# Tanh gate, two more accumulating DMAs, constants by DMA, two load queues and a loop hint in a layer norm, graph and tropical feed-forward kernel

## What was changed

In prepare, ScalarE's queue loads the constant rows of the tropical stage's four operand tiles (they were memsets and copies in that stage); the gate's bias and all coefficients are halved. The norm stage no longer stores dx for the blocks of ScalarE, and stores only its odd rows for those of VectorE; its store program on SyncE is unrolled. The tropical stage loads its first tiles on two queues and gives TensorE's loop a back edge hint. In the feed-forward stage the gate is Tanh, and three things move: ccv is added to cvx by a DMA, the bias bd is added to x1 by a DMA, and the last tile's down products go feature by feature. The order of VectorE's operations changes.

```diff
@@ stage_prepare, ScalarE
+                one, nought = (io["sel"][0, k:k + 1, :].partition_broadcast(HALF - SEL) for k in range(2))
+                for x, row, last in ((s.vx, one, 0), (s.ax, one, 0), (s.awt, nought, PARTS), (s.vwt, nought, PARTS)):
...
+                        act.dma_start(flat, row[last:].to_broadcast(list(flat.shape))).then_inc(const_in, 16)
+                for n in range(2):
+                    for g in range(2):
+                        for p0 in (0, HALF):
+                            act.dma_start(s.awt[p0:p0 + SEL, n, :, g], io["sel"]).then_inc(const_in, 16)
+                            for k in range(2):
+                                act.dma_start(s.vwt[p0 + k:p0 + SEL:2, n, :, g], io["sel"][k::2, k::2])\
+                                    .then_inc(const_in, 16)
                 act.wait_ge(turned, 1)
@@ stage_norm, SyncE
+                    if i < A_BLOCKS:
+                        for c in range(DH):
+                            sp.dma_start(xT_to[:, c], xT[:, par, c]).then_inc(out[par], 16)
+                    else:
+                        sp.dma_start(xT_to, xT[:, par]).then_inc(out[par], 16)
+                        sp.wait_ge(dxT_done, i + 1)
+                        if i < V_BLOCK:
+                            sp.dma_start(dx_to, dxT[:, par]).then_inc(out[par], 16)
+                        else:
+                            sp.dma_start(dx_to[1::2], dxT[1::2, par]).then_inc(out[par], 16)
@@ stage_tropical
+                load_first(sp, vx, (0, 8), v_begin(0), VW, vx_in)
...
-                for x in (vx, ax):
-                    for p0 in (PAD, HALF + PAD):
-                        pool.memset(x[p0:p0 + PAD], 1.0).then_inc(pad_done, 1)
...
-                with pe.Fori(0, NC * SPANS) as i:
+                with nc.Fori(0, NC * SPANS, engines=(mybir.EngineType.PE,), hint_back_edge=True) as i:
                     span(i)
...
+                load_first(act, ax, (0, 8), 0, AW, ax_in)
+                load_first(act, vx, (8, NU - 1), v_begin(0), VW, vx_in)
+                load_first(act, ax, (8, NU - 1), 0, AW, ax_in)
@@ stage_ffn
-    ORDER = ("x_pair", "end_sum", "c_pair", "end_sub", "c_pair2", "end_mul", "c_merge2",
-             "x_6", "c_4", "x_chain", "c_5", "x_7", "c_6", "c_7")
+    ORDER = ("x_pair", "c_pair", "c_pair2", "c_merge2", "x_6", "c_4", "end_sub", "x_chain", "c_5", "end_mul",
+             "x_7", "c_6", "c_7")
@@ GpSimd
+                for i in range(NI):
                     for f in range(FT):
+                        if i > 0 or f > 0:
+                            add_last(i - (f == 0), (f - 1) % FT)
+                        pool.wait_ge(alu_done, done(i, f, "c_7"))
+                        pool.dma_start(cvx[:, f % 2], ccv[:, f % 2], accum_op=ALU.add).then_inc(summed[f % 2], 16)
+                        if f == 1 and i > 0:
+                            add_bias(i - 1)
@@ TensorE
-                        if f < 0:
-                            mm = pe.matmul(ps_o[:, q % 2, k % OT], s.ident[:], s.bd[:], start=True, stop=False)
@@ ScalarE
-                    act.activation(gate[:, f % GR], ps_h[:, slot], ACT.Sigmoid, bias=s.bg[:, f:f + 1])\
+                    act.activation(gate[:, f % GR], ps_h[:, slot], ACT.Tanh, bias=s.bg[:, f:f + 1], scale=0.5)\
@@ VectorE, end of a step (f), done inside step f + 1
-                        dve.scalar_tensor_tensor(x, x, base[:, f:f + 1], ccv[:], ALU.add, ALU.add)\
-                            .then_inc(alu_done, 1)
-                    elif k == 1:
+                        dve.wait_ge(summed[f % 2], h * (2 * ADDS) + par * ADDS + f // 2 * 16 + 16)
                         dve.wait_ge(h_read, gelu_read(i, f))
-                        dve.tensor_tensor(x, x, g, ALU.subtract).then_inc(alu_done, 1)
+                        dve.scalar_tensor_tensor(x, g, -0.5, x, ALU.mult, ALU.add).then_inc(alu_done, 1)
                     else:
-                        dve.tensor_tensor(x, x, gate[:, f % GR], ALU.mult).then_inc(alu_done, 1)
+                        dve.scalar_tensor_tensor(x, gate[:, f % GR], 1.0, x, ALU.add, ALU.mult).then_inc(alu_done, 1)
```

More of the change, by code:

```diff
@@ L35 @@
 A_WIDE, V_WIDE = 976, 992
+A_COUNT, V_COUNT = 6, 9
+BANK = 512
 def steps(eng, n, body):
@@ L138, in stage_prepare @@
         cut_done = sem("p_cut_s")
+        const_in = sem("p_const")
         NLOAD = 14
@@ L183, in _ @@
             def _(act):
+                one, nought = (io["sel"][0, k:k + 1, :].partition_broadcast(HALF - SEL) for k in range(2))
+                for x, row, last in ((s.vx, one, 0), (s.ax, one, 0), (s.awt, nought, PARTS), (s.vwt, nought, PARTS)):
+                    for p0 in (SEL, HALF + SEL):
+                        flat = x[p0 + last:p0 + HALF - SEL]
+                        flat = flat.rearrange("p a b -> p (a b)") if last == 0 else \
+                            flat.rearrange("p a b g f -> p (a b g f)")
+                        flat = flat.rearrange("p (r f) -> p r f", f=P)
+                        act.dma_start(flat, row[last:].to_broadcast(list(flat.shape))).then_inc(const_in, 16)
[6 more added lines that the diff above has]
+                                    .then_inc(const_in, 16)
                 act.wait_ge(turned, 1)
@@ L659, in _ @@
                 load(1, 1)
-                steps(sp, NI - 2, step)
+                for i in range(NI - 2):
+                    step(i, i // 2, i % 2)
                 store(NI - 2, 0)
@@ L825, in halves, with load_first @@
             return (0, 0, BANK), (HALF, BANK, width)
+        def load_first(eng, x, units, begin, width, arrived):
+            u0, u1 = units
+            k = part_of(u0)
+            eng.sem_inc(arrived[k], (GROUP[k] - PARTS) * X_IN)
+            for p0, lo, hi in halves(width):
+                for m in range(PARTS):
+                    of = s.dxs_d[m, u0 * UNIT:u1 * UNIT, begin + lo:begin + hi]
+                    eng.dma_start(x[p0 + m * UNIT:p0 + (m + 1) * UNIT, u0:u1, 0:hi - lo],
+                                 of.rearrange("(u j) t -> j u t", j=UNIT)).then_inc(arrived[k], 16)
         with nc.Block() as block:
@@ L949, in _ @@
                 load_rows(1)
+                for x in (*aout, *vout):
+                    pool.memset(x[:], 0.0).then_inc(room_clear, 1)
                 for half in range(2):
@@ L1059, in _ @@
             def _(dve):
[L1060 to L1068, removed]
                 dve.sem_inc(v_maxed, 2 * XR)
@@ L1133, in stage_ffn @@
     DOWN_SLOTS = FT - 2
-    DOWN = TT * (FT + 1) // DOWN_SLOTS
-    TAKE = {-(-(q + 1) * OT * (FT + 1) // DOWN): q for q in range(OQ)}
-    assert (NP, FT % GR, FT % TR, X0 + 3, DOWN * DOWN_SLOTS) == (8, 0, 0, NP, TT * (FT + 1))
+    DOWN = -(-TT * FT // DOWN_SLOTS)
+    TAKE = {-(-(q + 1) * OT * FT // DOWN): q for q in range(OQ)}
+    assert (NP, FT % GR, FT % TR, X0 + 3) == (8, 0, 0, NP)
     with ExitStack() as ctx:
@@ L1171, in stage_ffn @@
         added = [[sem(f"f_added{par}{k}") for k in range(2)] for par in range(2)]
+        summed = [sem(f"f_summed{k}") for k in range(2)]
         ADDS = FT // 2 * 16
+        bias_in = sem("f_bias_in")
         x1v = s.x1_d.rearrange("(n p) d -> p n d", p=P)
@@ L1222, in step @@
                             sp.wait_ge(alu_done, (i * FT + f - TR + 1) * DV)
-                        sp.dma_start(t[:, f % TR], s.t_d[f * P:(f + 1) * P, ds(i * W + A_WIDE, W)]).then_inc(ld_t[f % TR], 16)
+                        if not (is0(i) and f == 0):
+                            load_t(i, f)
                         if f == 0 and not is_last(i):
@@ L1235, in _ @@
                 load_x1(NI - 1)
-                store(NI - 1)
-                sp.wait_ge(out, NI * 16)
+                for q in range(OQ):
+                    sp.wait_ge(o_done, (NI - 1) * OQ + (q + 1))
+                    sp.dma_start(ov[:, (NI - 1) * TT + q * OT:(NI - 1) * TT + (q + 1) * OT], x1[:, q * OT:(q + 1) * OT])\
+                        .then_inc(out, 16)
+                sp.wait_ge(out, (NI - 1) * 16 + OQ * 16)
             @block.gpsimd
             def _(pool):
-                pool.wait_ge(tables_done, 5)
+                pool.wait_ge(tables_done, 3)
                 for f in range(FT):
@@ L1245, in _, with add_last, add_bias @@
                         pool.tensor_scalar(diag[:, f, m], s.ident[:], slope, None, ALU.mult).then_inc(diag_done, 1)
-                def step(i, h, par):
-                    for f in range(FT):
[L1249 to L1258, removed]
+                def add_last(i, f):
+                    if f < FT - 1:
+                        pool.wait_ge(alu_done, done(i, f + 1, "end_mul"))
+                    elif is_last(i):
+                        pool.wait_ge(alu_done, NI * FT * DV + ENDS)
+                    else:
+                        pool.wait_ge(alu_done, done(i + 1, 0, "end_mul"))
+                    pool.dma_start(cl[:, i % 2, f], cvx[:, f % 2], accum_op=ALU.add).then_inc(added[i % 2][f % 2], 16)
+                def add_bias(i):
```

(152 more changed lines are left out.)

69 lines of the change are left out of this document (25 added, 44 removed).

## What the kernel has to compute

```python
x = x + gnn(layernorm(x), adj)          # x: 64 x 256 x 256, 16384 tokens of 256
x = x + ffn(layernorm(x))
def ffn(xf):                            # F = 1024 features, P = 8 pieces
    t = max_d(xf[:, None, :] + Wt[None]) + bt
    cvx = max_p(t * sl_cvx + of_cvx); ccv = min_p(t * sl_ccv + of_ccv)
    trop = s * cvx + (1 - s) * ccv      # s = sigmoid(alpha)
    classical = gelu(xf @ Wc + bc)      # exact gelu
    g = sigmoid(xf @ Wg + bg)
    return (g * trop + (1 - g) * classical) @ Wd + bd
```

## The kernel as it stood

| | value |
|---|---|
| median of 3 runs | 14729.18 us (14722.13 to 14733.91) |
| profiled execution, its time and span | 14728.3 us, span 14726.2 us |
| mean granted TensorE clock | 0.973 of full speed |
| busy over the span | PE 72%, DVE 95%, ACT 92%, POOL 76% |
| prepare | 0 to 41 us |
| norm stage | about 1189 to 1428 us; 1300 to 1350: DMA share 0.98, 329 GB/s, granted clock 0.60 |
| tropical stage | 1430 to 12368 us |
| feed-forward stage | 12373 to 14726 us; first chain head at 12402.80, last piece joined at 14678.1 |
| feed-forward, 13000 to 13200 us | PE busy 190.97, DVE 189.26, ACT 191.59 us, granted clock 0.97 |
| idle of ACT behind PE, 1450 to 12365 us | 167.1 us in 25 waits, longest 82.2 |
| accumulating DMA of a step | 512 KB, 4.4 us from issue to landing |

### Its profile

One profiled execution on the slowest core, in us unless ns is written; L12 is line 12 of the kernel. 1 busy time (PEld: TensorE's weight loads), 2 busy tenths in 40 slices (PEclk: granted clock), 3 DMA queues, 4 the chain that ended last, 5 costly groups with the idle time before them and its releaser, 6 DMA issues. The chain is left out here.

```text
span 14726.2 us, 234843 instructions
## 1 busy us (share of the span) xinstructions
PE 10602.6 (72%) x53340; PEld 3996.6 (27%) x53340; DVE 13932.6 (95%) x12807; ACT 13560.6 (92%) x15112; POOL 11216.3 (76%) x4808
## 2 busy tenths in 40 slices
PE   8995566666666666666666666666666666999998
PEld 5664111111111111111111111111111112454454
DVE  6775899999999999999999999999999998999998
ACT  3444899999999999999999999999999998999998
POOL 2333999999999999999999999999999990000000
PEclk9996899999999999999999999999999999999999
DMA  2116788888888888888888888888788885333332
GB/s 58 46 44 221 255 276 271 272 275 272 274 271 277 271 275 272 271 275 279 275 273 270 275 273 272 275 271 277 270 273 275 273 274 173 79 83 80 84 78 71
DMA packets 1077229, 3287.93 MB, mean 223 GB/s; under 512 B 118296, under 2 KB 344352, under 8 KB 1074086
## 3 DMA queue, kind: packets, MB, share of 16 engines
q1 hardware_dynamic: 987180, 2784.16, 57.3%
q0 software_dynamic: 89216, 493.12, 10.1%
HBM read 3045.97 MB, written 163.79 MB: 218 GB/s over the span
## 5 line engine op out<-in xcount | busy, mean ns | idle before, releaser
L1051 ACT ACTIVATE t_achain<-t_achain 128x976 f32<-128x976 f32 x12240 | 10737.4, 1252 | 168.1 <-PE t_achain L999 167.1
L1084 DVE SCALAR_TENSOR_TENSOR t_vchain<-t_row,cut,t_vchain 128x992 f32<-128x992 f32 x9144 | 10681.8, 1251 | 102.9 <-PE t_vchain L999 56.9
L999 PE MATMUL t_achain<-t_ax,t_awt 64*128 64x464 bf16 (+1 forms) x24576 | 4786.4, 380 | 3580.0 <-ACT t_achain L1051 3137.7
L967 POOL TENSOR_TENSOR t_grun<-t_grun,t_grow 128x1600 f32<-128x1600 f32 x2040 | 7264.4, 3561 | 6.7
L999 PE MATMUL t_vchain<-t_vx,t_vwt 64*128 64x480 bf16 (+1 forms) x18432 | 3626.5, 376 | 98.1 <-DVE t_vchain L1084 63.6
L999 PEld LDWEIGHTS t_achain<-t_ax,t_awt 64*128 64x128 bf16 x24576 | 1183.2, 93 | 7890.2 <-ACT t_achain L1051 7724.3
L970 POOL TENSOR_SCALAR t_grun<-t_grun,wt 128x1600 f32<-128x1600 f32 x2040 | 3233.8, 1585 | 0.1
L1255 POOL DMA_DIRECT2D f_cl<-f_cvx x128 | 109.6, 857 | 2185.4 <-DVE f_cvx L1454 2165.3
L999 PEld LDWEIGHTS t_vchain<-t_vx,t_vwt 64*128 64x128 bf16 x18432 | 910.8, 93 | 1036.6 <-DVE t_vchain L1084 986.6
L1390 ACT ACTIVATE f_piece<-f_t,f_rel,coef 128x1024 f32<-128x1024 f32 x768 | 920.2, 1231 | 0.2 <-DVE f_ccv L1505 0.2
L1287 PE MATMUL f_chain<-f_t,f_diag 128*128 128x512 f32 x1536 | 790.2, 640 | 176.3 <-ACT f_chain L1403 170.2
(11 more groups left out here) (129 smaller groups left out, 6758.4 us busy)
## 6 DMA issues: line engine op xcount, KB each, us to landing
t_row<-dx_scratch SPq DMA_DIRECT2D x4608, 496.0 KB, 5.8
t_grow<-dx_scratch POOLq DMA_DIRECT2D x256, 1600.0 KB, 10.8
f_t<-t_scratch SPq DMA_DIRECT2D x128, 512.0 KB, 3.6
f_cl<-f_cvx POOLq DMA_DIRECT2D x128, 512.0 KB, 4.4
t_scratch<-t_vout SPq DMA_DIRECT2D x74, 496.0 KB, 5.0
t_vx<-dxs_scratch SPq DMA_DIRECT2D x591, 48.0 KB
t_vx<-dxs_scratch SPq DMA_DIRECT2D x591, 45.0 KB
dxs_scratch<-n_part SPq DMA_DIRECT2D x96, 256.0 KB, 3.9
```

The lines of the kernel that those rows point to most:

```text
L967: pool.tensor_tensor(grun[:, f], old, src, ALU.add).then_inc(g_moved, 1)
L999: mm = pe.matmul(chain[:, lo:hi], weights[p0:p0 + HALF], x[p0:p0 + HALF, 0:hi - lo], start=first, stop=True, skip_group_check=True)
L1051: act.activation(achain[g][:, 0:AW], achain[g][:, 0:AW], ACT.Relu).then_inc(a_relued, 1)
L1084: ins = dve.scalar_tensor_tensor(chain, row[:, r], cut, chain, ALU.max, ALU.max)
```

## Expected

Norm stage bound by DMA; TensorE pacing six of eight last-stage steps. Savings of 78 + 45 + 22 + 15 + 11 + 24, less 18, made 177 us less, 14552 us; predicted 14555, range 14490 to 14640.

## Timing with the edit

New time over old: 0.9967, so close to no change.

The changed kernel takes 14675.17 us (median of 6 runs, 14668.18 to 14680.45) beside 14729.28 us of the kernel before (6 runs): ratio 0.9967, 95% interval 0.9957 to 0.9977. That is 54 us less; 177 were forecast. Its profiled execution has a span of 14678.4 us, 47.8 less than before.

| stretch | before, us | after, us | difference | forecast |
|---|---|---|---|---|
| prepare, to the start of the graph layer | 41.2 | 131.2 | +90.0 | +18 |
| graph layer | 1147.7 | 1148.5 | +0.8 | 0 |
| norm stage | 241.6 | 225.3 | -16.3 | -22 |
| tropical stage, to its last activation | 10935.9 | 10820.2 | -115.7 | -123 |
| last stage: to its first chain head | 36.5 | 13.6 | -22.9 | |

What follows compares the result with a forecast made beforehand.

Steps and rivals of the forecast that it cites:

- The constants in the first stage: In the first stage, loading the constants by about 16,000 pieces of 256 bytes was to cost 18 us more.
- the price of a piece: In the first stage, the cost of 256-byte pieces, estimated from 6,144 that took 21 us.
- The steady part of the last stage: In the last stage after its start, steps of about 17.1 us beside a mean of 17.77 before: 15 us less.
- a ring of ten operations and a DMA: In the last stage, ten operations (12.0 us) and one accumulating DMA (4.8 to 5.5) make about 17.1 us a step.
- TensorE's own pace: In the last stage, TensorE sets six of eight steps: heads 17.20 us apart, 0.4 us shorter without the bias products.
- The 4 us a tile: In the last stage, the bias DMA, once a tile, was to delay the product's accumulating DMA by some 4 us.
- the loop hint: At TensorE's loop back edges in the tropical stage, 45 us saved of ScalarE's 59 us idle over the 11.
- the earlier start: Tropical stage: with constants in place and two queues, its start moves from near 1530 to about 1450 us, 78 less.
- Norm stage: Normalising stage, bound by DMA (share 0.98): 22% fewer bytes in 11 of 32 tiles, 11% in 17, about 22 us less.
- Start and first tile of the last stage: At the start of the last stage, 11 us less.
- Tail: From the last product to the end, 44 us, 35 of them down products; overlapping most of these saves 24 us.
- The strongest way to end slower: Last stage: both accumulating DMAs and the t load make VectorE wait every step, 19.3 us each, about 14760 us; slower 0.03.

## Looking back

### Why the prediction was wrong

The direction was right and the size was not: 177 us less were forecast, 54 measured. Two terms were mis-sized, by 72 and 41 us. They are the main causes of the outcome; the others came out within 8 us each.

**The constants in the first stage: forecast 18 us more, measured 90.** The forecast took 16,000 pieces of 256 bytes at the rate of 6,144 pieces in 21 us, measured on loads of 48 rows with a source of their own. But eight of the new loads repeat one row for all partitions, and of those two took 27 us to issue: over the first 30 us ScalarE's queue had 6.1% of the 16 engines, one engine's worth. They held up ScalarE, whose first activation came at 108.5 us instead of 18.5, and the small loads of the other queue with it. With the same values read from rows that lie apart the queue had 88.6%, the first stage ended at 72 us instead of 131, and the kernel took 14615.11 us, 60 less.

So the step that failed first is the price of a piece: it was taken from a transfer of another shape, and that is 59 us of the 72. The rest is a step on the path. ScalarE issues these loads itself, before its first activation, and from there the stage needs 22.7 us in all three traces; the forecast counted the transfers and not that this chain starts behind them. With the rows apart the first activation still came 31 us later than before the change, where 18 were forecast.

The Trainium skill, "DMA: Bandwidth & Descriptors", section "Why a DMA increments its semaphore by 16 and not by 1", says that a transfer runs on the largest number of engines, up to 16, that divides the slowest outer sizes of both its patterns. For 16 rows that lie apart the trace agrees, with more than 14 engines' worth. For 16 rows that repeat one source row it measured one engine's worth; which outer size such a source gives the instruction, no run here shows.

**The steady part of the last stage: forecast 15 us less, measured 26 more.** In a step of this stage ScalarE's first activation, the chain head, lets TensorE start its link matmuls; VectorE later multiplies the result of the step before, in cvx, by the gate (the product), and a DMA adds it to cl. The forecast saw that the product had moved from place six of VectorE's 14 operations to place ten of 13. It followed one buffer that hangs on the product, cvx: a ring of ten operations and a DMA, 17.1 us a step. It missed the second buffer that the product frees, the gate. With four gate buffers ScalarE must wait, before its second gate of a step, for the product that VectorE does late in the same step: 136 us in 2000 us of the stage. Its chain head comes late, TensorE stands up to 7.1 us and then runs its first links at half clock (3.78 us for four instead of 1.88). There were 70 such waits of TensorE in the 2000 us, beside 30 before. The four steps of a tile in which gates are made take 18.4 to 19.7 us on the mean, the four between them 15.7 to 17.9, and the mean is 17.90. (Before, a tile's first two steps took 19.4 and 19.0 us and the other six 17.0 to 17.2.)

With two gate buffers more, and all DMAs and the order as they were, the kernel took 14570.58 us, 105 less, and a step after the first tile 17.06 us. With ccv added by VectorE again, so that the product is back in place six, it took 14550.01 us, 125 less, and a step 16.93. So the late product is the main cause of this loss, and the gate buffer its larger part. The remaining 20 us can be the cvx ring or the load of the added DMA; no run separates them.

That 17.06 stands so near to the forecast 17.1 is partly luck. With six gate buffers most steps take 16.8 us, with TensorE working without a gap. That is TensorE's own pace, which the forecast had too, as 17.20 less 0.4 for the bias products. The mean comes to 17.06 by the two or three longer steps of a tile. The 4 us a tile that were counted for the bias DMA did not show either: the longest wait of VectorE for the product's DMA was 2.4 us.

**What held.** The tropical stage was forecast 123 us shorter and is 116: without the loop hint the kernel took 14724.18 us, 49 more, where 45 were counted. The difference, 67 us where 78 were counted, is put down to the earlier start and was not run alone. Norm stage: 22 forecast, 16 measured. Start and first tile of the last stage: 11 forecast, 9 measured, but as the sum of 23 less at the start and 14 more in the first eight steps. Tail: 24 forecast, and 24 measured from the last chain head to the end. That agreement hides two terms. From the last product to the end, which is what was forecast, it is 15.7 us instead of 44.0, 28 less; the product itself comes 4 us later behind the last head, behind the new DMA. The strongest way to end slower (VectorE waiting for colliding DMAs, 19.3 us a step) did not come: its waits for the product's DMA stayed near 1.1 us a step, and what ScalarE lost at the gate weighed more. The range, 14490 to 14640, left no room for two terms that fail at once.

### What to carry to other kernels

When an operation moves to a later place in a step, list every buffer that it frees, not only the one it writes: each is a ring of its own, and the one that comes round last decides. Before work moves from an engine to a DMA, ask whether that engine sets the step; if not, as here, the move can cost more by delaying what hangs on the result than it frees. Price small-piece DMAs by a transfer of the same pattern: look at the queue's share of the 16 engines, not at the bytes. And ask what the issuing engine must still do behind them.

### What the runs showed of the hardware

- A DMA whose source repeats one row of 256 bytes for 16 partitions, in 1024 pieces, ran at about one engine's worth (6.1% of 16 over 30 us); two cost their queue 27 us. A 4 KB load of the other queue took 53.5 us to land meanwhile, beside 4.4 in the kernel before. With rows that lie apart two cost 7.5 us, and the 4 KB load landed in 14.8.
- The hint at TensorE's back edge took ScalarE's waits from 61.5 to 13.3 us, over 11 edges of a long loop body, and 49 us from the kernel's time.
- After 7.13 us of idling TensorE ran four link matmuls in 3.78 us at a granted clock of 0.50, which is 1.2 GHz; four took 1.88 us in steps without a gap.
- Tanh and exact Gelu, alternating every step, needed two table loads in the whole stage where Sigmoid and Gelu needed 128, of 1283 ns each. The next activation followed such a load at once (13110.67 us plus 1.28, then 13111.96).
